# Squares of the hyperbolic arguments: from a pass of GpSimd to a second VectorE pass over PSUM

### What is the reference?

```python
def _hyp_attn(q, k, v, curv):                       # heads 6 to 9 of 16, each 16 wide; 2048 rows
    tq = jnp.sqrt(1.0 / curv + jnp.sum(q * q, axis=-1, keepdims=True))
    tk = jnp.sqrt(1.0 / curv + jnp.sum(k * k, axis=-1, keepdims=True))
    inner = jnp.einsum('bhtd,bhsd->bhts', q, k) - tq * jnp.swapaxes(tk, -1, -2)
    arg = jnp.maximum(-curv * inner, 1.0 + 1e-07)
    dis = jnp.sqrt(1.0 / curv) * jnp.arccosh(arg)   # log(arg + sqrt(arg * arg - 1))
    scores = 1.0 / (eps + dis) + _causal_bias(...)
    return jnp.einsum('bhts,bhsd->bhtd', jax.nn.softmax(scores, axis=-1), v)
...
outs = [sdpa of 6 plain heads, _hyp_attn of 4 heads, sdpa of 6 heads with normalized q and k]
x = x + layernorm(attention(layernorm(x)))
x = x + layernorm(soft mixture of 16 experts(layernorm(x)))
```

### What does the change do?

For each unit and head, VectorE now makes two passes over the side bank. The first writes max(x, limit) to the argument's tile as before. The second waits for the first, computes max(x, limit) times that tile, and writes the square to EH; only then is the bank free. GpSimd squares nothing, ScalarE's root waits for the last take of the unit, and the host's plan counts 0.75 us more for each take. `front_step` is renamed `vector_step`, and the semaphore `sq_done` goes.

```diff
+SQUARED_HEADS = (0, 1, 2, 3)
+SQUARE_US = 0.75
...
             flow[s].append(("take", n, h))
-            load[s] += TAKE_US
+            load[s] += TAKE_US + SQUARE_US * (h in SQUARED_HEADS)
...
                         x = hyp_tile(EH, n)
-                        act.wait_ge(sq_done, 2 * n + 2)
+                        act.wait_ge(side_free, bank_of["take", n, G - 1] + 1 + TWO)
                         a.activation(x, x, ACT.Sqrt, bias=k["m_one"][:, :]).then_inc(root_done, 1)
...
-                def square(n, half):
-                    if n >= 2:
-                        pool.wait_ge(sum_pool, n - 1)
-                    pool.wait_ge(side_free, bank_of["take", n, 2 * half + 1] + 1 + TWO)
-                    x = hyp_tile(A, n, half)
-                    g_.tensor_tensor(hyp_tile(EH, n, half), x, x, ALU.mult).then_inc(sq_done, 1)
...
-                    if m < NPAIR:
-                        for n in new:
-                            for half in range(2):
-                                side_until(where["root", m] - 6 + n % 2 * 2 + half)
-                                square(n, half)
...
                         c0 = pair_query(u // 2)
-                        v.tensor_scalar(A[:, u // 2 % 2, u % 2, h, c0:QT], src[:, c0:QT], ARG_MIN, None,
-                                        ALU.max).then_inc(side_free, 1)
+                        x = A[:, u // 2 % 2, u % 2, h, c0:QT]
+                        ins = v.tensor_scalar(x, src[:, c0:QT], ARG_MIN, None, ALU.max)
+                        if h in SQUARED_HEADS:
+                            step(ins)
+                            if h == SQUARED_HEADS[0] and u >= 2:
+                                dve.wait_ge(sum_pool, u - 1)
+                            ins = v.scalar_tensor_tensor(out=EH[:, u % 2, h, c0:QT], in0=src[:, c0:QT], scalar=ARG_MIN,
+                                                         in1=x, op0=ALU.max, op1=ALU.mult)
+                        ins.then_inc(side_free, 1)
```

More of the change, by code:

```diff
@@ L1023, in block_attend @@
     split_slot = {t[1:]: s for s in range(SLOTS_ALL) for t in flow[s] if t[0] == "split"}
-    front_steps = {s: [] for s in range(SLOTS_ALL)}
+    vector_steps = {s: [] for s in range(SLOTS_ALL)}
     for duo in range(FRONT_DUOS):
         for what in FRONT_AT:
-            front_steps[front_slot(duo, what)].append((what, duo))
+            vector_steps[front_slot(duo, what)].append((what, duo))
     for older, newer in zip(splits, splits[2:]):
@@ L1079, in block_attend @@
         k_loaded, q_first, q_loaded = k["k_loaded"], k["q_first"], k["q_loaded"]
-        (rows_loaded, front_step, front_log, rows_added, rows_normed, lengths_made, lengths_inverse, pool_step, pb_split,
-         length_stats) = map(sem, ["rows_loaded", "front_step", "front_log", "rows_added", "rows_normed", "lengths_made",
+        (rows_loaded, vector_step, front_log, rows_added, rows_normed, lengths_made, lengths_inverse, pool_step, pb_split,
+         length_stats) = map(sem, ["rows_loaded", "vector_step", "front_log", "rows_added", "rows_normed", "lengths_made",
                                    "lengths_inverse", "pool_step", "pb_split", "length_stats"])
@@ L1089, in block_attend @@
             sem, ["rz_ready", "split_step", "least_done", "hyp_pool", "hyp_act", "mask_step"])
-        sq_done, root_done, sum_pool, ln2_done, ln3_done, rec_done, sub_done = map(
-            sem, ["sq_done", "root_done", "sum_pool", "ln2_done", "ln3_done", "rec_done", "sub_done"])
+        root_done, sum_pool, ln2_done, ln3_done, rec_done, sub_done = map(
+            sem, ["root_done", "sum_pool", "ln2_done", "ln3_done", "rec_done", "sub_done"])
         def queries(g, qt):
@@ L1183, in _ @@
                             store_largest(task[1])
-                    for what, duo in front_steps[s]:
+                    for what, duo in vector_steps[s]:
                         if what == "turn_y":
@@ L1456, in _ @@
                 for s in range(SLOTS_ALL):
-                    roots = [task for task in front_steps[s] if task[0] in ("deviation", "deviation2", "lengths")]
+                    roots = [task for task in vector_steps[s] if task[0] in ("deviation", "deviation2", "lengths")]
                     for what, duo in roots:
@@ L1623, in _ @@
                 for m in range(NPAIR + 1):
-                    old, new = (2 * m - 2, 2 * m - 1), (2 * m, 2 * m + 1)
+                    old = (2 * m - 2, 2 * m - 1)
                     if m:
@@ L1671, in step @@
                     steps[0] += 1
-                    ins.then_inc(front_step, 1)
-                    dve.wait_ge(front_step, steps[0])
+                    ins.then_inc(vector_step, 1)
+                    dve.wait_ge(vector_step, steps[0])
                 def moments(nth, at, x):
@@ L1721, in front_task @@
                             v.tensor_scalar(out[:, u, :], src[:, u * C:(u + 1) * C], inverse_length[:, 1, at, u:u + 1],
-                                            None, ALU.mult).then_inc(front_step, 1)
+                                            None, ALU.mult).then_inc(vector_step, 1)
                         steps[0] += DUO
```

### What did one profiled run look like?

The page is one execution under the profiler, slowest core; times in us unless marked ns, Lnnn a source line. Parts: engine busy times, 40 slices in busy tenths (PEclk is TensorE's granted clock), DMA queues, the critical chain, the costliest instruction groups (busy, mean ns, idle before and its releaser), DMA issues. The chain is left out here.

```text
span 888.3 us, 10526 instructions; the slowest of 8 cores (881.8 to 888.3 us)
## 1 busy us (share of the span) xinstructions
PE 653.1 (74%) x3632; PEld 266.3 (30%) x3632; DVE 516.5 (58%) x1019; ACT 688.0 (77%) x770; POOL 628.6 (71%) x513
## 2 busy tenths in 40 slices
PE   2958428758877987688797788767856757668786
PEld 1635423212222222222122222222322322123574
DVE  1798716655666667566667567665645525212864
ACT  2557623968999999999998999897877879967443
POOL 3667703538697579779759677977879698695784
PEclk9989666897978899888799899898869887868897
DMA  4002496950100000100000001100000000000601
GB/s 124 24 1 88 120 242 127 165 132 0 49 11 10 1 19 20 68 1 20 1 1 1 1 1 48 35 19 1 14 12 1 13 12 1 12 1 1 131 1 48
DMA packets 40051, 34.94 MB, mean 39 GB/s; under 512 B 11774, under 2 KB 39230, under 8 KB 39486
## 3 DMA queue, kind: packets, MB, share of 16 engines
q1 hardware_dynamic: 39998, 34.27, 16.1%
HBM read 26.23 MB, written 8.03 MB: 39 GB/s over the span
## 5 line engine op out<-in xcount | busy, mean ns | idle before, releaser
L1748 DVE TENSOR_REDUCE b_mxp<-b_side 128x1 f32<-128x512 f32 (+3 forms) x400 | 228.2, 607 | 117.9 <-PE b_side L1261 72.5
L1480 POOL TENSOR_TENSOR b_EH<-b_A 128x1024 f32<-128x1024 f32 (+3 forms) x80 | 130.7, 1639 | 157.8 <-DVE b_A L1760 157.4
L1223 PE MATMUL b_score<-k_QS,k_KS 102*128 102x512 bf16 (+1 forms) x480 | 155.1, 397 | 118.8 <-ACT b_E L1372 102.1
L1372 ACT ACTIVATE b_E<-b_score 128x1024 f32<-128x1024 f32 (+1 forms) x240 | 209.3, 891 | 31.1 <-PE b_score L1226 17.7
L1261 PE MATMUL b_side<-k_KS,k_QS 102*128 102x512 bf16 (+3 forms) x400 | 148.6, 393 | 42.7 <-DVE b_mxp L1748 29.7
L1495 POOL TENSOR_TENSOR b_A<-b_A,b_M 128x1024 f32<-128x1024 f32 (+3 forms) x80 | 161.1, 2031 | 20.3 <-DMA b_M<-m_dram 10.7
L1485 POOL TENSOR_TENSOR b_A<-b_A,b_EH 128x2048 f32<-128x2048 f32 (+3 forms) x40 | 154.8, 3886 | 0.0
L1760 DVE TENSOR_SCALAR b_A<-b_side 128x512 f32<-128x512 f32 (+1 forms) x160 | 96.6, 633 | 74.3 <-PE b_side L1273 66.7
L1244 PE MATMUL b_out<-b_E,k_V 128*17 128x512 f32 (+1 forms) x960 | 128.6, 612 | 0.0
L1223 PEld LDWEIGHTS b_score<-k_QS,k_KS 102*128 102x128 bf16 x480 | 42.2, 104 | 218.6 <-ACT b_E L1372 137.5
L1386 ACT ACTIVATE b_A<-b_A 128x2048 f32<-128x2048 f32 (+3 forms) x40 | 66.3, 1657 | 30.5 <-POOL b_A L1485 30.5
(11 more groups left out here) (288 smaller groups left out, 952.0 us busy)
## 6 DMA issues: line engine op xcount, KB each, us to landing
parts<-k_KS SPq DMA_DIRECT2D x8, 768.0 KB
k_QS<-parts SPq DMA_DIRECT2D x72, 64.0 KB
b_M<-m_dram SPq DMA_DIRECT2D x4, 1024.0 KB, 4.9
k_KS<-parts SPq DMA_DIRECT2D x8, 384.0 KB
i_X<-x SPq DMA_DIRECT2D x4, 512.0 KB, 3.6
k_KS<-parts SPq DMA_DIRECT2D x8, 256.0 KB
c_w<-w SPq DMA_DIRECT2D x4, 512.0 KB, 6.2
k_QS<-parts SPq DMA_DIRECT2D x12, 128.0 KB
```

The source lines that it names most:

```text
L1223: ins = t.matmul(score[half][:, x, c0:QT], keys(g, h, kb * P, P), stack[0:KROWS, h, c0:QT], start=True, stop=not masked)
L1372: a.activation(E[:, n % 2, 2 * half:2 * half + 2, c0:QT], score[half][:, :, c0:QT], ACT.Exp).then_inc(e_ready, 1)
L1480: g_.tensor_tensor(hyp_tile(EH, n, half), x, x, ALU.mult).then_inc(sq_done, 1)
L1748: v.tensor_reduce(mxp[:, j * G + h, c:c + 1], src[:, 0:wide], AX_X, ALU.min if g == HYP_G else ALU.max).then_inc(side_free, 1)
```

### What were the times without the change?

| | |
|---|---|
| time, median of 3 runs | 898.02 us (893.99 to 905.02) |
| the profiled execution's own time | 890.15 us |
| its span, slowest core (core 6) | 888.3 us (cores 881.8 to 888.3) |
| busy over the span: TensorE, VectorE | 653.1 us (74%), 516.5 us (58%) |
| busy over the span: ScalarE, GpSimd | 688.0 us (77%), 628.6 us (71%) |
| granted clock, mean of each core | 0.845 to 0.861 |
| stretch 700 to 760 us: VectorE, ScalarE, GpSimd busy | 26.42, 51.83, 54.07 us of 60 |
| stretch 310 to 360 us: VectorE, ScalarE, GpSimd busy | 35.61, 45.36, 43.27 us of 50 |

### Faster or slower?

The kernel now needs 3.9% more time.

The changed kernel takes 931.4 us (median of 4 runs, 924.74 to 932.63), against 896.7 us for the kernel before in all its runs on the same chip: a ratio of 1.0387, 95% interval 1.0356 to 1.0418. It is 3.9% slower. The forecast was 888 us, in a range of 868 to 915 us.

A forecast was written before the change was run, and what follows sets the result against it. ScalarE was taken to bound the attention, busy 497.31 of 550 us. From 898 us, 25 us won on GpSimd's waits and 15 us lost on waits for scores gave 888 us, range 868 to 915 us.

The forecast's parts named there:

- most of that is hidden: Take slots: of VectorE's 2.6 us lag per pair, scores made a slot ahead and a long inverse behind hide most.
- VectorE's load would stay below ScalarE's: Attention, 210 to 760 us: VectorE's busy time rises from 338 to about 440 us, below ScalarE's 497.31.
- Its term for the loss: TensorE held at a side bank: ScalarE's 30.5 us of waits for scores grow by about half, 15 us lost.
- The crowding of the take slots: Four take slots per pair: VectorE's eight takes need 11.6 us against ScalarE's 9.0, so VectorE falls 2.6 us behind.
- its strongest way to the other side: Take slots: 2.6 us exposed in each of 20 pairs, 52 us, gain cut to some 20: 930 us.
- The gain: GpSimd relieved of squares: some 22 us of ScalarE's sum wait, a few more near 700 to 760 us; 25 won.
- GpSimd starts subtracting late because of the squares: GpSimd's order: the next pair's squares come before the subtraction; without them it starts when the inverses are done.
- GpSimd is late because it still subtracts: ScalarE's largest single wait, 30.5 us for GpSimd's sum of root and argument, arises because GpSimd is still subtracting.
- VectorE's 160 passes: VectorE gets 160 more passes of about a take's length, 0.687 us at full width: some 100 us.

### Why was the prediction wrong?

**The main cause of the 35 us lost** (896.7 to 931.4 us) is VectorE's added time itself: about 100 us in 160 passes. With 160 useless passes of 99.4 us put into the kernel before, behind the takes, holding no bank and awaited by nobody, the time rose by 28 us (892.8 to 921.1 us, ratio 1.0327). With the same passes at the root's slots instead it rose by 30 us (922.7 us, ratio 1.0348). The real second pass, with GpSimd still squaring as before, cost 44 us (895.2 to 939.1 us, ratio 1.0532). It reaches ScalarE through TensorE, which works in program order: it can't fill a side bank that VectorE has not emptied, so the next scores come late. In the changed kernel TensorE's waits for VectorE at the side banks rose from 54 to 92 us (means of the eight cores), and ScalarE's waits for scores from 30.5 to 80.8 us (slowest core).

**The step that failed: "most of that is hidden".** The prediction said that VectorE's load would stay below ScalarE's, that it would fall 2.6 us behind in the take slots, and that a score made one slot ahead and a long inverse behind would hide most of it: 15 us lost. Its term for the loss was 15 us; by the run with the pass and GpSimd's squares both, it was 44. The reasoning compared sums: VectorE at 440 us of the 550 us stretch of the attention (405 were measured, as the longer kernel gets through less in it) against ScalarE at 497. But VectorE does not work off a queue of its own here. Each chunk or take is a round trip: matmul, VectorE's pass, bank free, next matmul, and behind it in TensorE's order the next scores. ScalarE was busy for 90% of the stretch (497.31 of 550 us), with TensorE only a slot ahead, so there was little slack anywhere. Perfetto Trace Analysis in the Trainium skill, under "Optimizing Scalar/DVE Operations", speaks of this case: a vector engine that isn't saturated but causes bubbles, that is idle time, on other engines. The trace agrees: VectorE was busy for 405 of 550 us while ScalarE's waits for scores grew by 50 us.

**The crowding of the take slots was the wrong place to look.** The prediction, and its strongest way to the other side (2.6 us exposed in each of 20 pairs, 930 us), saw the cost in the four take slots, where VectorE's eight takes would outgrow ScalarE. The 930 us came close to the measured 931.4 by luck, as the mechanism is not borne out. The takes were cheaper than assumed: 1.32 us from start to start, not 1.45, so eight of them would outgrow ScalarE's 9.0 us by 1.6 us and not by 2.6. And the spare passes cost the same when they were moved out of the take slots; ScalarE's idle time ahead of its plain exponentials in the take slots then rose from 11.2 to 32.2 us, though VectorE had nothing more to do there. The backlog is carried along and shows some slots later.

**The gain was real and over-sized.** The prediction said 25 us. With the square left out of the kernel altogether, so that GpSimd is relieved and VectorE not burdened, the time was 883.2 against 895.2 us: 12 us, ratio 0.9881 (0.9817 to 0.9945). It expected 22 of the 30.5 us of ScalarE's wait for GpSimd's sum to go; 6 went there (30.5 to 24.4), and 11 in the changed kernel; the wait for the subtractions gave 7 more (16.4 to 9.6). The step that failed here is that GpSimd starts subtracting late because of the squares. With them gone it stood idle for 224.8 us before its subtractions, 203.5 of them until ScalarE's inverses were made, and in all 20 pairs its first addition still started directly behind its work before it (in 19 of them the subtraction of the pair before), on average 4.7 us after the first root's end instead of 5.6. That GpSimd is late because it still subtracts was right; that the squares hold up the subtraction was wrong for the most part.

**What was right.** The gain and the loss are separate and nearly add up: 0.9881 x 1.0532 = 1.0407, against 1.0348 measured with both and the old plan. VectorE's 160 passes took about as long as forecast, 102.1 us for some 100, and each 691 ns at full width for 687.

**Not the cause.** With the chunks put back into the slots where they were, the changed kernel still took 924.4 us (ratio 1.0348, 1.028 to 1.0416), so the new plan explains at most a small part. Nor does the loss come from a lower granted clock in the main: the median of the cores over all executions was 0.849 in that kernel, against 0.853 before, and 0.847 against 0.856 with the 160 spare passes behind the takes, which cost 28 us.

**What stays open.** The hold of a side bank for two passes probably costs something on top: the real pass cost 5.3% and the spare passes 3.3%, with ScalarE's waits for scores 66.2 against 50.0 us and TensorE's for VectorE at the side banks 98 against 83 us. The kernel that freed the bank after the first pass (925.4 us) can't tell, as its second pass took 19.5 us more. And the granted clock fell on part of the cores of the changed kernel, to 0.81 from 0.85; in the profiled execution those took 930 us, while a core at 0.852 took 914.4, which is still 27.6 us more than the same core before (886.8, at 0.861). With the chunks back in their old slots the clock was 0.849 and the loss 29 us (895.2 to 924.4) instead of 35, so the new plan and the lower clock together account for some 6 us, which is within the intervals. No run here told the two apart, and why the clock fell stays open.

### What carries over to other kernels?

Before moving work to an engine with free time, ask who stands in order behind it: an engine busy for 62% of the stretch that is one leg of a round trip through two banks has no free time if the others wait for each trip, and here 100 us added cost about 30, in both places tried. Price the two halves of a move by themselves, the relief without the burden and the burden without the relief; one of each showed here that 44 us were paid for 12. And where waits show is not where they are made: a pass put into one slot came out as idle time several slots later.

### What did the runs show of the hardware?

Where the square was made from SBUF alone, 128 full-width passes took 841 ns on average, against 691 for the pass that reads PSUM and SBUF:

```profile
L1755 DVE TENSOR_TENSOR b_EH<-b_A 128x512 f32<-128x512 f32 x128 | 107.6, 841 | 4.4
```

On that core 98 of them, sorted from the trace by whether a GpSimd operation of over 1 us was running at the same time, took 692 ns on average, and the 30 that met one took 1326 ns on average, up to 2684. In the changed kernel the second passes, which read the bank and one tile, took 691 ns on average in either case (101 alone, 27 beside GpSimd). SBUF — State Buffer in the Trainium skill, under "SBUF: two separate sides", says that a VectorE operation with two SBUF inputs and a GpSimd operation that reads SBUF hold a shared pair of ports by turns, each for its whole length. The trace agrees: the longest pass, 2684 ns, began 0.2 us after a GpSimd subtraction of 2.4 us had begun and ended 0.5 us after its end. The changed kernel's choice to read the bank a second time instead of the tile avoids that, at the price of holding the bank.
